# A transformer layer on eight cores: the two blocks of rotation tables requested by ScalarE instead of SP

**Profile.** How to read it: one execution, slowest core, us unless ns; L and a number is a source line. 1 busy time by engine, 2 the same in 40 slices (tenths; PEclk the granted TensorE clock), 3 DMA queues, 4 the chain that set the end, 5 groups by cost and what they waited for, 6 DMA issues and landing times.

```text
span 109.9 us, 2296 instructions; the slowest of 8 cores (109.1 to 109.9 us)
## 1 busy us (share of the span) xinstructions
PE 100.7 (92%) x782; PEld 64.2 (58%) x782; DVE 88.9 (81%) x264; ACT 80.5 (73%) x165; POOL 61.6 (56%) x72
## 2 busy tenths in 40 slices
PE   4959989999999999999999998999999999999840
PEld 1425857864773556544444866746776685766730
DVE  0367999999968695938869877888999879999880
ACT  4011577678973789999992899998998998998700
POOL 6942000004020496998476923599499999978600
PEclk9999999999999999999999999999999999999999
DMA  1789998700000000000000000000000000000003
GB/s 48 82 255 322 368 286 267 303 21 3 6 0 0 0 0 6 0 3 0 0 0 0 6 0 0 3 0 6 0 0 0 0 0 6 3 0 3 0 0 96
DMA packets 2748, 5.74 MB, mean 52 GB/s; under 512 B 672, under 2 KB 2096, under 8 KB 2480
## 3 DMA queue, kind: packets, MB, share of 16 engines
q1 hardware_dynamic: 2736, 5.60, 17.4%
HBM read 5.33 MB, written 0.26 MB: 51 GB/s over the span
## 4 chain that ended last, share of the span: by engine, by line
PE 82%; DVE 5%; DMA 4%; ACT 3%; issue 2%; POOL 0%; SPq 0%; DVEq 0%; ACTq 0%
PE ps_s L636 19%; PE ps_o L568 9%; PE ps_s L554 8%; PE ps_m L689 7%; PE ps_m L528 5%; PE ps_s L507 4%; DMA X<-x 4%; PE ps_x L689 4%; PE ps_s L528 3%; PE ps_m L526 2%; PE ps_o L689 2%; PE ps_o L644 2%; PE ps_x L540 2%; PE ps_x L621 2%; PE ps_s L526 1%
## 5 line engine op out<-in xcount | busy, mean ns | idle before, releaser
L426 POOL TENSOR_SCALAR low<-low 128x512 f32<-128x512 f32 x16 | 26.9, 1679 | 7.0 <-ACT low L800 6.1
L756 ACT ACTIVATE probs<-ps_s 128x512 f32<-128x512 f32 x40 | 21.6, 601 | 1.6 <-PE ps_s L554 1.2
L411 POOL TENSOR_SCALAR_AFFINE_SELECT probs<-probs 128x512 f32<-128x512 f32 x16 | 10.4, 662 | 21.4 <-ACT probs L756 21.3
L636 PE MATMUL ps_s<-x2hl,gu_hi 128*128 128x512 f16 (+2 forms) x96 | 20.9, 308 | 0.5 <-ACT low L800 0.3
L939 DVE TENSOR_REDUCE negmax<-ps_m 128x1 f32<-128x512 f32 (+3 forms) x30 | 18.0, 634 | 2.9 <-PE ps_m L528 2.8
L791 ACT ACTIVATE glu<-ps_s,gate_b,w_neg 128x512 f32<-128x512 f32 (+2 forms) x24 | 15.1, 635 | 1.1 <-PE ps_s L636 1.0
L800 ACT ACTIVATE low<-ps_s,up_b,w_neg 128x512 f32<-128x512 f32 (+2 forms) x24 | 14.8, 636 | 0.7 <-PE ps_s L636 0.5
L636 PE MATMUL ps_s<-x2hl,gu_lo 128*128 128x512 f16 (+2 forms) x48 | 14.5, 308 | 0.0
L401 POOL TENSOR_SCALAR gu_hi<-gu_s,w_scale 128x512 f16<-128x512 f32 x8 | 12.9, 1620 | 1.8 <-DVE w_scale L924 1.6
L554 PE MATMUL ps_s<-Qs,Ks 128*128 128x512 bf16 x40 | 13.6, 380 | 0.0
L1019 DVE SCALAR_TENSOR_TENSOR acts<-low,glu 128x512 f32<-128x512 f32 x16 | 11.7, 733 | 1.5 <-POOL low L426 0.9
(11 more groups left out here) (174 smaller groups left out, 188.6 us busy)
## 6 DMA issues: line engine op xcount, KB each, us to landing
gu_s<-gate_up SPq DMA_DIRECT2D x1, 2048.0 KB, 15.3
dn_s<-down SPq DMA_DIRECT2D x1, 1024.0 KB, 15.6
selq_s<-sel_q SPq DMA_DIRECT2D x1, 768.0 KB, 8.6
con<-consts SPq DMA_DIRECT2D x1, 384.5 KB, 6.0
X<-x SPq DMA_DIRECT2D x2, 128.0 KB, 3.4
con_a<-consts_a SPq DMA_DIRECT2D x1, 256.0 KB, 6.8
out<-y_out SPq DMA_DIRECT2D x4, 64.0 KB, 1.6
selk_s<-sel_k SPq DMA_DIRECT2D x1, 192.0 KB, 6.7
```

Source lines behind the costliest of these rows:

```text
L426: pool.first(g.tensor_scalar(low[:, e % RING], low[:, e % RING], 2 * LIMIT, None, ALU.min)).then_inc(clip_done, 1)
L636: last = pe.first(mm(bank[:, at], w[:, e, which, :], x2hl[:, xp, at], start=(k == 0), stop=(k == 2)))
L756: act.first(a.activation(probs[:, slot(t, j), kk, half, :], ps_s[:, s % SCORE_BANKS, :], ACT.Exp)).then_inc(exp_done, 1)
```

**Timings so far.**

| what | before |
|---|---|
| time, median of 3 runs | 111.45 us (111.18 to 111.52) |
| profiled execution: span of the slowest core | 109.9 us |
| spans of the eight cores | 109.1 to 109.9 us |
| mean granted TensorE clock, median of each die | 0.997 and 0.996 |
| busy: PE, DVE, ACT, POOL | 92%, 81%, 73%, 56% |
| chain that ended last: PE, DVE, DMA, ACT | 82%, 5%, 4%, 3% |
| loads (q1), written or read in all | 5.60 MB, most of it in the first 20 us |

**Computes.**

```python
# x: (512, 128) of one core
x = x + attention(layernorm(x))      # q, k, v = xn @ wq, wk, wv; q and k rotated by cos/sin of the position
x = x + experts(layernorm(x))        # top 4 of 16 by router logits, softmax of the four

def _apply_rope(t, cos, sin):
    t1, t2 = jnp.split(t, 2, axis=-1)
    return jnp.concatenate([t1 * cos - t2 * sin, t1 * sin + t2 * cos], axis=-1)
```

**Change tried.** The two requests go from SP's program to the head of ScalarE's. Their semaphores, sizes and readers stay as they are.

```diff
@@ SP's program
             sp.dma_start(w_s[:], w_qkv).then_inc(wqkv_in, 16)
-            sp.dma_start(con[:], consts).then_inc(con_in, 16)
-            sp.dma_start(con_a[:], consts_a).then_inc(con_a_in, 16)
             sp.dma_start(selk_s[:].rearrange("p b c d -> p (b c d)"), sel_k_in).then_inc(selk_in, 16)
@@ ScalarE's program
             act = Queue(engine)
             a = nc.scalar
+            a.dma_start(con[:], consts).then_inc(con_in, 16)
+            a.dma_start(con_a[:], consts_a).then_inc(con_a_in, 16)
```

**Predicted.** The prediction took the kernel, where the change acts, to be bound by its input's arrival, the second half of X. Of 2.4 us table transfer, 1.0 us delays X: 111.45 + 1.0 = 112.45 us; predicted 112.4 us, range 111.1 to 113.5 us.

**After the run.** Run time went up by 5.9%.

| what | before | after |
|---|---|---|
| time, median of 4 executions of each | 111.48 us (111.18 to 111.67) | 117.95 us (117.52 to 118.69) |
| ratio, 95% interval | | 1.0591 (1.0566 to 1.0616) |
| span of the slowest core in the trace | 109.9 us (core 0) | 116.3 us (core 2) |

The account below looks back on a forecast made before the run.

Parts of the forecast that it names:

- The direction: Whole kernel: predicted slower, 112.4 us; chances slower 0.65, same 0.2, faster 0.15.
- the start of the slowest core waits for the second half of X: Kernel start: second half of X waited for over 4.35 us, until its first statistics at 5.93 us; VectorE idle 1.21 us.
- its lateness is carried to the end one to one: After X's second half: nearly all TensorE work without slack, so any loss or gain at the start reaches the end unchanged.
- tables landing sooner buy nothing: Tables off the chain: late-half block lands at about 8.6 us, first read at 9.11 us; early-half block also ready early.
- ScalarE has the time to ask: ScalarE's start: it loses nothing, as its first activation at 7.94 us is far behind two issues and its table load.
- way to the other side: SP's queue without the 640 KB: X lands up to 1.2 us sooner, kernel 110.4 us; chance of faster 0.15.
- how late X comes: Start: 640 KB of tables is 2.4 us of transfer at 268 GB/s; an estimated 1.0 us is left and delays X.
- gaps of the transfer engines: While X is awaited: engines not full (share 0.31 at 4.5 to 5.0 us), so over half the 2.4 us should fit.

**Why the prediction was wrong in size.**

**What was right.** The direction; that the start of the slowest core waits for the second half of X, and that its lateness is carried to the end one to one where TensorE was already waiting for X or nearly so (core 3: X 1.83 us later, the span 1.8 us longer; on core 6, whose first transposes had waited for TensorE's filler matmuls, X 2.37 us later and the span 0.7 us longer); that tables landing sooner buy nothing on the slowest core (after, they are first read when TensorE delivers, at 13.87 us, not when they land; before, VectorE did wait for `con` on cores 4, 5 and 2, for 1.26, 0.62 and 0.16 us, but these were not the slowest); that ScalarE has the time to ask.

The forecast's way to the other side, X up to 1.2 us sooner with the tables out of SP's queue, did not come (its sum is 111.45 - 1.2 = 110.25 us, not the 110.4 stated); with the tables asked for only once the first half of X was in, the statistics of the second half started at 5.31 us at the latest, against 5.93 before.

**The term that was mis-sized: how late X comes.** The prediction put the 640 KB of tables at 2.4 us of transfer, let more than half of it go into gaps of the transfer engines, and left 1.0 us for X. Measured, the second half of X came 4.2 us later on the slowest core (statistics at 9.92 against 5.76 us) and 4.7 us later on another. The gaps were read from a mean over 16 engines (busy share 0.31 at 4.5 to 5.0 us), which does not show that X's own packets found an engine free; what the single engines did stands in no view. Up to 9 us the slowest core had moved 1.4 MB (its GB/s, second by second, from 2 to 9 us: 20, 282, 238, 162, 163, 217 and 331), more than X and the tables together (0.92 MB), and X was still not complete. So it was not the bytes at some rate that set the time. On this core each half of X landed with the table block beside it: `con` at 6.8 us and the first half's statistics at 6.98, `con_a` at 9.7 and the second half's at 9.92. With only one of the blocks on ScalarE's queue, X's second half came 0.4 us (for 256 KB) and 1.3 us (for 384 KB) later than the latest one before, against 4.5 us for both, in one traced execution each, for the 384 KB the quickest of four. This fits a second half that is late only if the other queue still has something to move when its turn comes, but that is not shown.

**The term that was missing: TensorE's clock.** The prediction treated lateness as a pure shift. But the filler, matmuls on a tile of zeros that keep TensorE busy at the start, had ended at 6.5 to 7.8 us before, when data came; with data at 11.45 us TensorE idled for 4.96 us on the slowest core, its clock fell to 1.2 GHz, and the first products ran at 634 instead of 380 ns until about 18 us. That is 2.4 us on that core (the rotation of the last queries starts 6.58 us later, 4.16 of them from X). With 35 more filler matmuls and X just as late, the clock stayed at 2.4 GHz and the kernel took 115.76 instead of 117.95 us. The Trainium skill's page "TensorE: Matmul & The Clock Gate" (What's actually happening) says that "the default state is throttled, and activity releases the throttle"; the granted clock of 0.50 from 12 to 18 us agrees.

**The cause.** The kernel is 6.5 us slower because 640 KB of tables, which no core read before 8.5 us, are now asked for ahead of and beside the 256 KB of X that everything waits for: about 4.2 us through X and 2.4 us through the clock that falls meanwhile, on the slowest core, whose span grew by 6.6 us. Three trials show it. The 2.2 us that more filler gave back, with X just as late, are the clock's part. With ScalarE asking only once the first half of X was in, the second half's statistics started at 4.1 to 5.3 us again (before: 4.1 to 5.9), while SP's later loads stood as far forward as in the changed kernel; so those are not what delays X. (`con` then took 15.17 us beside the expert weights, and the kernel 122.25 us: asking later on a second queue was no cure.) With the same tables asked for ahead of X in SP's own queue the kernel took 116.42 us, so their being ahead does harm without a second queue; but X is then asked for 0.9 us later, and its second half is waited for over 6.10 us, against 8.35 in the changed kernel and 4.35 before. How the 6.5 us divide between the order and the second queue is therefore open. The Trainium skill's page "DMA: Bandwidth & Descriptors" (Issuing engines are not separate DMA queues) has transfers started by ScalarE, SP or GpSimd run on the same 16 DMA engines and interleave; X and the tables landing together (6.98 us with 6.8, 9.92 with 9.7) agree. Before, the order in one queue kept the tables behind X; the change gave that up to save two issues of 0.43 us that were not on the path.

**What stays open.** Which of the 16 engines hold up X's last packets, since the views show only their mean; why the halves of X land with the table blocks; why GpSimd's minima with a constant took 1784 instead of 1680 ns in the two kernels with one block on each queue; and why the kernel with only the 384 KB block on ScalarE, whose traced execution had X at 7.25 us, took 117.11 us in the median.

**What to carry to other kernels.**

Before a load is moved to another engine's queue, look at what its place in the old queue kept behind what: here the order in one queue let the load that everything waits for go first, and the second queue gave that up. In these runs an idle share of the transfer engines was no room for a load beside a critical one; as a first estimate, let the small load land with the large one beside it. And when data comes later than TensorE's filler lasts, add the matmuls at the lower clock to the shift.

**What the runs showed of the hardware that I had not expected.**

Cores 0 and 1, 2 and 3, 4 and 5, 6 and 7 behave as pairs under this contention, mostly one being served well and the other badly, and which one changes from run to run. In the trace of the changed kernel (us from the first to the last instruction):

```profile
core 0: 112.9 us, clock 0.984
core 1: 116.0 us, clock 0.971
core 2: 116.3 us, clock 0.959
core 3: 111.1 us, clock 0.997
core 4: 113.5 us, clock 0.985
core 5: 115.4 us, clock 0.983
core 6: 110.4 us, clock 0.992
core 7: 115.3 us, clock 0.969
```

In another execution of it the spans were 116.1, 112.6, 115.3, 112.3, 115.7, 111.6, 116.4 and 111.4 us, the other core slow in three of the four pairs; in a third the last pair came to 114.5 and 115.0 us, both slow. In the kernel with 35 more filler matmuls the statistics of the second half of X started, core by core, at 9.43 and 7.05, 7.25 and 10.00, 6.70 and 9.65, 9.97 and 7.00 us. Since the metric is the slowest core, the badly served ones set the time. The Trainium skill's "HBM Reference" (Specifications (TRN2)) has the two cores of a pair share the bandwidth of one memory domain. That this is what makes the pairs is not isolated by any run here.
